# Row loads of the expert units moved from SyncE and ScalarE to GpSimd

**Trace summary.** How to read it: one execution, slowest core, us unless ns; L and a number is a source line. 1 busy time by engine, 2 the same in 40 slices (tenths; PEclk the granted TensorE clock), 3 DMA queues, 4 the chain that set the end, 5 groups by cost and what they waited for, 6 DMA issues and landing times. The chain is left out here.

```text
span 311.8 us, 9961 instructions
## 1 busy us (share of the span) xinstructions
PE 254.1 (82%) x3769; PEld 177.9 (57%) x3770; DVE 115.1 (37%) x389; ACT 32.4 (10%) x77; POOL 69.1 (22%) x111
## 2 busy tenths in 40 slices
PE   1899999999999869798536446978979977989980
PEld 0858768768678435555423144756656654656660
DVE  3034445445443255435222022344444343524420
ACT  0311111021011102000100000100101101101000
POOL 1002203213126023512211001222223212113331
PEclk9999999999999975999989557999999999979997
DMA  7999899999999999512499948078999999999930
GB/s 259 355 358 367 287 356 363 375 327 397 376 380 359 358 415 414 186 50 59 152 373 400 406 158 298 18 286 336 425 422 421 423 422 421 424 422 420 420 149 7
DMA packets 21288, 100.11 MB, mean 321 GB/s; under 512 B 3258, under 2 KB 7166, under 8 KB 12052
## 3 DMA queue, kind: packets, MB, share of 16 engines
q1 hardware_dynamic: 16316, 93.65, 78.0%
q0 software_dynamic: 2432, 4.69, 4.2%
q10 hardware_dynamic: 2520, 1.49, 1.7%
HBM read 95.13 MB, written 5.14 MB: 322 GB/s over the span
## 5 line engine op out<-in xcount | busy, mean ns | idle before, releaser
L390 PE MATMUL bank<-W,area 128*32 128x256 f32 x1024 | 70.9, 417 | 21.3 <-issue 17.3
L401 PE MATMUL bank<-W,area 128*32 128x128 f32 x2048 | 71.6, 285 | 16.4 <-issue 15.4
L401 PEld LDWEIGHTS bank<-W,area 128*32 128x32 f32 x2048 | 58.8, 114 | 25.6 <-issue 20.9
L390 PEld LDWEIGHTS bank<-W,area 128*32 128x32 f32 x1024 | 37.1, 118 | 44.8 <-issue 30.1
L896 POOL DMA_INDIRECT out<-area,out_at x32 | 31.4, 982 | 128.4 <-DVE area L732 117.5
L321 PEld LDWEIGHTS bank<-xnT,area 128*128 128x128 f32 (+1 forms) x384 | 45.1, 195 | 4.7 <-issue 4.6
L328 PE MATMUL bank<-area,hidT 128*100 128x512 f32 (+1 forms) x96 | 46.8, 601 | 0.0
L321 PE MATMUL bank<-xnT,area 128*128 128x100 f32 (+1 forms) x384 | 45.5, 281 | 1.4 <-issue 1.4
L709 DVE STREAM_TRANSPOSE area<-bank 128x256 f32<-128x256 f32 x32 | 14.4, 450 | 75.3 <-PE bank L390 48.8
L502 ACT ACTIVATE area<-area 128x256 f32<-128x256 f32 x32 | 13.3, 416 | 169.0 <-PE bank L401 112.7
L732 DVE SCALAR_TENSOR_TENSOR area<-bank,area 128x128 f32 (+1 forms) x28 | 9.8, 351 | 34.0 <-PE bank L401 33.4
(11 more groups left out here) (93 smaller groups left out, 148.9 us busy)
## 6 DMA issues: line engine op xcount, KB each, us to landing
W<-in_w SPq DMA_DIRECT2D x64, 1024.0 KB, 18.5
area<-in_ctx_main SPq DMA_DIRECT2D x8, 1280.0 KB
area<-in_ctxT_a SPq DMA_DIRECT2D x8, 768.0 KB, 8.7
area<-in_ctxT_b SPq DMA_DIRECT2D x8, 676.0 KB, 7.5
xs<-in_x SPq DMA_DIRECT2D x8, 200.0 KB
area<-in_ctx_rest SPq DMA_DIRECT2D x8, 160.0 KB
area<-rows ACTq DMA_DIRECT2D x18, 66.0 KB
area<-rows SPq DMA_DIRECT2D x10, 66.0 KB
```

Of the source, the lines that this page charges most:

```text
L390: last = nc.tensor.matmul(p_h[U * q:U * q + U, 0:FQ], curT[:, U * k:U * k + U], mine, start=(k == 0), stop=(k == KD - 1), tile_position=(0 ...
L401: last = nc.tensor.matmul(p_y[U * q:U * q + U, 0:DQ], hT[:, U * c:U * c + U], W2[:, slot, c, DQ * q:DQ * q + DQ], start=(c == 0), stop=(c ...
```

**Old kernel.**

- time, median of 3 runs: 315.61 us (312.08 to 318.27)
- profiled execution, its own time: 313.6 us
- span of its trace: 311.8 us
- PE, PE weight load busy: 254.1 us (82%), 177.9 us (57%)
- VectorE, ScalarE, GpSimd busy: 115.1, 32.4, 69.1 us
- DMA: 100.11 MB, mean 321 GB/s
- weight loads by SyncE in the expert stage: 48 halves of 1024 KB from 152.33 us on

**Computes.**

```python
xn  = layernorm(x)
h1  = einsum('eth,efh->etf', xn, ctx)              # 722 scores per token
x2  = x + einsum('etf,efh->eth', gelu_tanh(h1) * h1, ctx)
t   = layernorm(x2).reshape(800, 512)
logits = t @ router_w                              # 16 experts
e   = argmax(logits);  w = sigmoid(logits[e])
out = x2 + w * (gelu(t @ w1[e] + b1[e]) @ w2[e] + b2[e])
# w1 (16, 512, 1024), w2 (16, 1024, 512): 4 MB for each expert
```

**Change tried.** SyncE keeps the load of unit 4 only and goes on to b2 and the weights; GpSimd loads units 5 to 7, then two units ahead of each output, and signals `s_land` when they have landed; ScalarE issues no loads. `row`, `pos` and the inverse roots get three buffers in place of two. b2 of experts 0 to 3 is still spread by one matmul, that of the other twelve comes by a broadcast DMA for each quarter. All sixteen weight halves of the first four experts are issued up to batch 7 (`EARLY`). The blank row for the first rows of `rows` is kept in `head`, and the one for the pads is written after the last attention.

```diff
-BY_SP = 14
+OWN = 8
+NEAR = 12
+RB = 3
-EARLY = (0, 0, 1, 1, 1, 2, 4, 3)
+EARLY = (0, 0, 1, 1, 1, 2, 4, 7)
-        row = sb("row", [T, 2, ROW])
+        row = sb("row", [T, RB, ROW])
...
@@ SyncE @@
+                    sp.dma_start(b2q[:, :, :], b2[0:SLOTS].rearrange("e (q d) -> q e d", q=Q)).then_inc(s_b2, 16)
                 load_weights(EARLY[b])
-            load_weights(4 * SLOTS - sum(EARLY))
...
-            with sp.Fori(SLOTS + 1, 8) as j:
-                load_unit(sp, j, s_near)
-            with sp.Fori(8, BY_SP) as j:
-                load_unit(sp, j, s_mid)
+            sp.wait_ge(s_x2, NB)
+            sp.wait_ge(s_xnps, NB)
+            for q in range(Q):
+                sp.dma_start(b2s[U * q:U * q + U, SLOTS:, :],
+                             b2[SLOTS:, DQ * q:DQ * q + DQ].unsqueeze(0).to_broadcast([U, E - SLOTS, DQ])
+                             ).then_inc(s_b2_rest, 16)
+            sp.wait_ge(s_plan, 1)
             with sp.Fori(1, E // SLOTS) as g:
@@ PE @@
-            spread_b2(0)
+            nc.tensor.matmul(p_xb[:, :], sel, b2q[:, :, :].rearrange("q e d -> q (e d)"), start=True, stop=True
+                             ).then_inc(s_b2ps, 1)
...
-            spread_b2(1)
             first_layer(3, 3, 16)
-            spread_b2(2)
             second_layer(2, 2, 16)
-            pe.wait_ge(s_b2v, 1)
-            spread_b2(3)
@@ ScalarE @@
-            for j in range(BY_SP, BY_SP + 2):
-                load_unit(act, j, s_far)
             n = units(act)
...
-            with act.Fori(0, threes) as i:
-                gelu_unit(i + 3)
-                for k in range(3):
-                    load_unit(act, 3 * i + (BY_SP + 2 + k), s_rest)
-            with act.Fori(3 * threes + (BY_SP + 2), n) as j:
-                load_unit(act, j, s_rest)
-            with act.Fori(threes + 3, n) as j:
+            with act.Fori(3, n) as j:
                 gelu_unit(j)
@@ VectorE @@
             def next_tokens(j):
-                if isinstance(j, int) and j <= SLOTS:
-                    dve.wait_ge(s_pre[j] if j < SLOTS else s_unit4, 16)
+                if isinstance(j, int):
+                    dve.wait_ge(s_pre[j] if j < SLOTS else s_own[j - SLOTS], 16)
+                else:
+                    dve.wait_ge(s_land, j + 1)
...
@@ GpSimd @@
-            for j in range(SLOTS):
-                scatter_unit(j, j % 2, 16 * (j // 2) if j > 1 else None)
-            pool.wait_ge(s_plan, 1)
-            pairs = pool.snap((units(pool) + 1) // 2)
-            with pool.Fori(SLOTS // 2, pairs) as i:
+            scatter_unit(0, 0, None)
+            pool.wait_ge(s_blank, 1)
...
+            for j in range(SLOTS + 1, OWN):
+                load_unit(pool, j, s_own[j - SLOTS])
+            scatter_unit(1, 1, None)
...
+            for j in range(2, SLOTS):
+                for k in range(2):
+                    load_unit(pool, OWN + 2 * (j - 2) + k, s_ld)
+                scatter_unit(j, j % 2, 16 * (j // 2))
+                pool.wait_ge(s_ld, 32 * (j - 1))
+                pool.sem_inc(s_land, 2)
...
+            loading, pairs = pool.snap(less // 4), pool.snap((less + (NEAR - 2)) // 2)
+            with pool.Fori(0, loading) as i:
                 for r in range(2):
-                    scatter_unit(2 * i + r, r, 16 * i)
+                    for k in range(2):
+                        load_unit(pool, 4 * i + (NEAR + 2 * r + k), s_ld)
+                    scatter_unit(2 * i + (SLOTS + r), r, 16 * i + 32)
+                    pool.wait_ge(s_ld, 64 * i + (16 * (NEAR - OWN) + 32 * r + 32))
+                    pool.sem_inc(s_land, 2)
+            with pool.Fori(4 * loading + NEAR, n) as j:
+                load_unit(pool, j, s_ld)
+            pool.wait_ge(s_ld, 16 * less + 16 * (NEAR + 1 - OWN))
+            pool.sem_inc(s_land, 4)
+            with pool.Fori(loading, pairs) as i:
+                for r in range(2):
+                    scatter_unit(2 * i + (SLOTS + r), r, 16 * i + 32)
```

More of the change, by code:

```diff
@@ L116, in build @@
         tT = sb("tT", [P, KD, T])
-        row = sb("row", [T, 2, ROW])
+        row = sb("row", [T, RB, ROW])
         bn_x, ag_x, ve_x, rs_x = sb("bn_x", [T, 6]), sb("ag_x", [T, 2]), sb("ve_x", [T, 1]), sb("rs_x", [T, 1])
         bn_t, ag_t, ve_t, rs_t = sb("bn_t", [T, 6]), sb("ag_t", [T, 2]), sb("ve_t", [T, 1]), [
-            row[:, i, :].rearrange("p (q d) -> p q d", q=Q)[:, :, DQ + 2] for i in range(2)]
+            row[:, i, :].rearrange("p (q d) -> p q d", q=Q)[:, :, DQ + 2] for i in range(RB)]
         top_s = sb("top_s", [T, 1])
@@ L124, in build @@
         rank_tmp, rank = sb("rank_tmp", [T, E]), sb("rank", [T, 1])
-        pos = [sb(f"pos{i}", [T, 1], U32) for i in range(2)]
+        pos = [sb(f"pos{i}", [T, 1], U32) for i in range(RB)]
         short = sb("short", [1, SLOTS])
@@ L132, in build @@
         unit_f, eof, colof = sb("unit_f", [MAXU, 2]), sb("eof", [1, MAXU], I32), sb("colof", [1, MAXU], I32)
-        n_less = sb("n_less", [1, 2], I32)
+        n_less = sb("n_less", [1, 1], I32)
         out_at = [sb(f"out_at{i}", [P, 1], U32) for i in range(2)]
         head = sb("head", [P, SLOTS, XW])
+        no_rows = head[:, :, :].rearrange("p r d -> p (r d)")
         warm = sb("warm", [1, 1])
         pad_of, pad_n = sb("pad_of", [P, PADS, Q])[:, :, :], sb("pad_n", [P, PADS])[:, :]
-        nothing, pad_at = sb("nothing", [P, ROW]), sb("pad_at", [P, PADS], U32)
+        pad_at = sb("pad_at", [P, PADS], U32)
         used = 0
@@ L151, in build @@
         xr = part(MAXU * XW).rearrange("p (r d) -> p r d", r=MAXU)
+        nothing = part(ROW)
         prefix = part(E * E)[0:MAXU, :].rearrange("p (e n) -> p e n", e=E)
@@ L154, in build @@
         b2s = xs4[:, :, :].rearrange("p a d -> p (a d)").rearrange("p (e d) -> p e d", e=E)
-        b2q = area[0:Q, 2 * (SC * D + KD * S) - E * DQ:]
-        assert used + E * DQ <= 2 * (SC * D + KD * S) and E * DQ <= KD * S
+        b2q = sb("b2q", [Q, SLOTS, DQ])
         ident, neg_half = con[:, C_ID:C_ID + P], con[0:T, C_NH:C_NH + 1]
@@ L169, in build @@
         p_xa, p_xb, p_xn, p_t, p_att, p_lg, p_rk, p_y = bank
-        p_h, p_blk, p_b2 = p_xa, p_xn, (p_xb, p_att, p_t, p_xb)
+        p_h, p_blk = p_xa, p_xn
         s_con0, s_zero = sem("s_con0"), sem("s_zero")
@@ L175, in build @@
         s_w1, s_w2 = ([sems(f"{n}_{i}_", 2) for i in range(SLOTS)] for n in ("s_w1", "s_w2"))
-        s_b2, s_row = sem("s_b2"), sems("s_row", 2)
-        s_unit4, s_near, s_mid, s_far, s_rest, s_blank = (
-            sem(n) for n in ("s_unit4", "s_near", "s_mid", "s_far", "s_rest", "s_blank"))
+        s_b2, s_b2_rest, s_row = sem("s_b2"), sem("s_b2_rest"), sems("s_row", RB)
+        s_own, s_ld, s_land, s_blank = sems("s_own", OWN - SLOTS), sem("s_ld"), sem("s_land"), sem("s_blank")
         s_x1ps, s_tps, s_lgps = sems("s_x1ps", 2), sem("s_tps"), sem("s_lgps")
@@ L264, in _ @@
                     load_x(b + 3)
[L265 to L271, removed]
-            load_weights(4 * SLOTS - sum(EARLY))
             sp.wait_ge(s_att, NB)
-            for i in range(2):
-                sp.wait_ge(s_row[i], 16 * (NB // 2))
+            for i in range(RB):
+                sp.wait_ge(s_row[i], 16 * len(range(i, NB, RB)))
             sp.wait_ge(s_pad[0], 16)
[L280 to L283, removed]
-            with sp.Fori(SLOTS + 1, 8) as j:
-                load_unit(sp, j, s_near)
-            with sp.Fori(8, BY_SP) as j:
-                load_unit(sp, j, s_mid)
+            sp.dma_start(xr[:, SLOTS, :], rows[U:2 * U, :].rearrange("t (q d) -> q t d", q=Q)).then_inc(s_own[0], 16)
+            sp.wait_ge(s_x2, NB)
[5 more added lines that the diff above has]
+            sp.wait_ge(s_plan, 1)
             with sp.Fori(1, E // SLOTS) as g:
@@ L311, in transpose_x2 @@
                 for q in range(Q):
-                    last = nc.tensor.transpose(p_t[:, T * q:T * q + T], row[:, b % 2, XW * q:XW * q + DQ],
+                    last = nc.tensor.transpose(p_t[:, T * q:T * q + T], row[:, b % RB, XW * q:XW * q + DQ],
                                                ident[0:T, 0:T])
@@ L409, in transpose_tokens @@
                 nc.tensor.transpose(p_blk[:, 0:P], cur, ident).then_inc(s_blk, 1)
-            def spread_b2(i):
-                nc.tensor.matmul(p_b2[i][:, :], sel, b2q[:, D * i:D * i + D], start=True, stop=True).then_inc(s_b2ps, 1)
             pe.sem_inc(s_y, 1)
@@ L484, in _ @@
             act.dma_start(rows.rearrange("(e n) d -> n e d", e=E)[0:U, 0:SLOTS, :],
-                          nothing[0:U, :].unsqueeze(1).to_broadcast([U, SLOTS, ROW])).then_inc(s_empty, 16)
+                          no_rows[0:U, :].unsqueeze(1).to_broadcast([U, SLOTS, ROW])).then_inc(s_empty, 16)
             copy_rows(p_xn, xnT, s_xnps, s_xnT, 0)
@@ L506, in _ @@
                 gelu_unit(j)
[L508 to L513, removed]
-            for j in range(BY_SP, BY_SP + 2):
-                load_unit(act, j, s_far)
-            n = units(act)
```

(110 more changed lines are left out.)

**After the run.** Run time went up by 4.5%.

The changed kernel is slower: 328.9 us median of ten runs against 315.46 us for the kernel before beside it, a ratio of 1.0448 (95% interval 1.040 to 1.0496). The profiled execution took 324.28 us with a span of 322.6 us, 10.8 us more than the span before. Some executions of a kernel take 1.5% or more above its fastest; the ratios leave these out, the medians do not.

What follows compares the result with a forecast made beforehand. The prediction took the expert stage's weight stream at the DMA ceiling as the bound. Output 3 at about 145 us, eight outputs in 51 and one in about 10 put output 12 at 206 instead of 217, so 315.6 becomes 304 us (289 to 319).

Steps and rivals of the forecast that it cites:

- the new pace: Expert stage, outputs 3 to 12: GpSimd's two loads and landing wait set each output's time, about 6.4 us.
- ScalarE's stall: Before output 12, ScalarE's row loads between GELUs (three take 19.44 us) delay freeing of weight buffers; the change removes them.
- fewer b2 matmuls: Ahead of output 3: three fewer b2 matmuls move that output from 147.33 to about 145 us.
- the landing of 5 us: GpSimd's wait for two row loads per output: estimated 5 us, with DMA engines partly idle and two loads in a row.
- 6.4 us for an output: Outputs after 3, before the last four loads: each takes about 6.4 us, eight take 51 us.
- The sum: GpSimd's time per output: 2 x 0.69 us issue plus 5 us landing, about 6.4 us.
- about 10 us for the output behind the last four loads: Output 12, behind GpSimd's last four row loads: takes about 10 us, coming at 206 instead of 217 us.
- The rival: Pair lands after 9.7 us, an output takes 11 us, output 12 at about 245, kernel 344 us; unlikely, no separate chance.
- the weights, at 420 GB/s: From output 12 on, weights stream as before near the DMA ceiling of 420 GB/s and set the end.

**Why the prediction was wrong.**

The forecast was 304 us (289 to 319), faster; the kernel took 328.9 us, 4.5% slower than before.

**The main cause.** The 32 outputs are counted from 0, and a turn is the time from the scatter of one output to that of the next. In the changed kernel GpSimd waits, after each output, until the two row loads it issued ahead of it have landed, and before output 12 until the last four have. GpSimd also frees the output buffers, so VectorE stood 63.3 us for it between 142 and 235 us, and the PE 33.9 us for VectorE. With the same loads and these waits put two outputs later, the kernel took 298.09 us, 30.8 us less; with the last wait alone put off it took 318.29 us, 10.6 us less.

**What held: the new pace.** The prediction named the mechanism, a new pace: GpSimd's loads and wait set the time of an output, and the PE cannot run ahead with two output buffers. It also expected ScalarE's stall to go and the weights to start earlier; they started at 142.01 instead of 152.33 us. It expected nothing from the batch stage, and 2 us from fewer b2 matmuls ahead of output 3; output 3 came 4.6 us earlier (142.74 instead of 147.33 us). With the row loads left as they were, all other parts of the change gave 0.75%.

**What failed: the landing of 5 us, and so 6.4 us for an output.** The sum took two issues and one landing, estimated for DMA engines that are partly idle on average. That is right where the engines are quiet: in five of eight turns the pair landed within 4.4 to 6.0 us of its second load. In the other three, between 157 and 190 us, it stood in a burst of weights (294 GB/s on the DMA engines) and took 8.8 to 10.4 us, so these turns took 10.2 to 11.5 us and the others 5.7 to 7.4. Of the four loads ahead of output 12 the last had landed 9.03 us after its issue; in a kernel without the weight loads of experts 4 to 15 it was 3.85 us. The mean per output was 8.28 us; without those weights it was 6.56, near the 6.4 of the sum. Over eight outputs the miss is 8 x 1.9 = 15 us, nearly all of it in the three turns. In one of these the PE also stood 3.25 us of its own, for a reason that stays open. The old kernel took 8.10 us per output with ScalarE's stalls: one stall was exchanged for another of the same size, and nothing was won there.

The Trainium skill, "DMA: Bandwidth & Descriptors", section "Queues, rings and completion order", says that each DMA engine goes round-robin over the queues that have work, a whole packet at a time; the 3.85 and 9.03 us agree with loads that share the engines with the weights, though no run here shows single packets taking turns. The Trainium skill gives, in "DMA: Bandwidth & Descriptors", section "Anatomy of one DMA — SWDGE (gpsimd) path", a fit for one DMA (2.0 us plus bytes over 436 GB/s), from which a load of 66 KB is an estimate of 2.2 us; the trace has 3.85 us for one behind three others, and 9.03 us beside the weights, far from the fit.

**What failed: about 10 us for the output behind the last four loads.** It took 24.19 us: 7.08 us of waiting for the last pair, four loads at 1.75 us, 8.35 us of waiting for them, and the output itself. The sum had one landing and 0.69 us for an issue; a load at an address read from memory costs GpSimd 1.75 us in such a row, and there were two landings in series. Without the later weights the gap was still 14.09 us, so some 4 us of the miss are the second landing and the longer issues, and some 10 us the weights' traffic. This gap is 14 us of the miss and, against the 4.63 us of the kernel before, 19.6 us of loss, more than the 16.4 us by which output 12 came later.

**The rival was the nearer one.** The way to the other side was a landing of 9.7 us and 344 us in all. It was held unlikely on the ground that a slow PE empties the DMA engines and so shortens the landing. That happened, but late: the first three long turns came while the engines moved 294 GB/s (157 to 190 us); only behind them did the traffic fall to 180 GB/s and the landing to 4.4 to 5.2 us, and ahead of output 12 both were up again (333 GB/s, 10.2 us). So the time came out 25 us above the forecast and 15 us below the rival's.

**A reason that did not hold in the changed kernel, without costing anything.** The prediction took the weights, at 420 GB/s, as what sets the end. From output 12 to the last output it took 85.1 us with no weights loaded at all and 85.3 us in the changed kernel. An output takes 4.48 us there, of which the matmuls of a unit fill 4.21 (1.93 first layer, 0.33 transpose, 1.95 second layer), and the PE was busy 76.6 of the 85.3 us: the PE bounds, and the weights just keep up. Before, the stretch took 88.4 us, and there the PE stood 3.5 us for weights. The date of output 12 therefore moved the end nearly one to one (16.4 us there, 13.2 at the last output).

**What to carry to other kernels.**

Before a transfer is given to an engine that also frees buffers or signals others, write that engine's order down turn by turn: a wait for a landing in it stops everything that it would release, however idle the engine looks (GpSimd was busy 28% of the span). Put the wait one or two turns behind the issue, with a semaphore of its own for each group of transfers in flight (the kernel of 298.09 us used three). Size a landing by the traffic at the moment of its issue and not by the mean of the stretch, and look at the last turn of a loop on its own: here putting off the wait for the remainder of four loads won back 10.6 of the 13.4 us that were lost.

**What the runs showed that was not expected.**

- The last of four row loads of 66 KB by GpSimd landed 3.85 us after its issue with the weight loads taken away and 9.03 us beside them.
- Four loads in a row, each at an address read from a register, started 1.75 us apart with and without the weights, of which about 0.7 us are the issue itself.
- DMA engines at 420 GB/s for 57 us (242 to 299 us) were not the bound in the changed kernel: with 12 GB/s in their place the stretch from output 12 to the last took as long.
- With the waits put off, one output still took 12.06 us, with the PE standing 4.35 us inside a first layer; what it waited for is not shown.
